# Uneven image groups, a lead of three rows on one lane, and a chunk normalised on GpSimd, in a convolution scan

**Profiler page.** The page is one execution under the profiler, slowest core; times in us unless marked ns, Lnnn a source line. Parts: engine busy times, 40 slices in busy tenths (PEclk is TensorE's granted clock), DMA queues, the critical chain, the costliest instruction groups (busy, mean ns, idle before and its releaser), DMA issues.

```text
span 2024.2 us, 28167 instructions
## 1 busy us (share of the span) xinstructions
PE 1954.2 (97%) x8806; PEld 1657.6 (82%) x8806; DVE 1789.8 (88%) x3444; ACT 1600.2 (79%) x2910; POOL 564.0 (28%) x317
## 2 busy tenths in 40 slices
PE   2699999999999999999999999999999999999998
PEld 0578888888888888888888888888888888888887
DVE  6988988889988988898999888898998888898887
ACT  7799999998989878987798889898656665666653
POOL 3122222222222222222222222222222222222223
PEclk6799999999999999999999999999999999999999
DMA  9755756665666445655565655557233423342322
GB/s 395 300 174 177 222 169 206 196 204 212 195 190 207 152 159 182 206 180 177 185 206 177 194 165 184 173 186 226 98 106 132 153 98 120 126 145 98 123 98 74
DMA packets 217508, 352.62 MB, mean 174 GB/s; under 512 B 8336, under 2 KB 200848, under 8 KB 217360
## 3 DMA queue, kind: packets, MB, share of 16 engines
q1 hardware_dynamic: 217360, 350.82, 52.8%
HBM read 232.83 MB, written 117.96 MB: 173 GB/s over the span
## 4 chain that ended last, share of the span: by engine, by line
PE 94%; DVE 2%; DMA 2%; issue 1%; ACT 1%; SPq 0%; POOLq 0%; POOL 0%; DVEq 0%; ACTq 0%
PE y_ps L463 56%; PE minus_ps L463 19%; PE one_ps L463 19%; DMA xr<-in_x 2%; DVE bn L757 1%; ACT xn L582 0%; DVE z L860 0%; DVE e L870 0%; DVE xn L938 0%; DVE z L872 0%; SPq L330 0%; DVE middle L881 0%; ACT unused L630 0%; DVE z L856 0%; DVE e L888 0%
## 5 line engine op out<-in xcount | busy, mean ns | idle before, releaser
L443 POOL TENSOR_TENSOR xr<-positive,xr 128x800 f32<-128x800 f32 (+1 forms) x292 | 545.1, 1867 | 1398.4 <-DVE middle L881 1050.2
L463 PE MATMUL y_ps<-ends,w 128*128 128x264 f32 (+3 forms) x3504 | 788.8, 382 | 2.3 <-DVE ends L895 2.3
L582 ACT ACTIVATE xn<-xr,norm 128x102 f32<-128x102 f32 x1520 | 776.4, 583 | 2.4 <-DVE norm L819 2.4
L463 PEld LDWEIGHTS y_ps<-ends,w 128*128 128x128 f32 x3504 | 658.2, 190 | 107.2 <-issue 3.9
L463 PE MATMUL y_ps<-e,w 128*128 128x264 f32 (+3 forms) x1752 | 438.6, 387 | 5.7 <-DVE e L870 4.7
L463 PE MATMUL one_ps<-middle,w 128*128 128x264 f32 (+3 forms) x1752 | 438.4, 386 | 1.5 <-ACT plus_one L594 1.3
L463 PE MATMUL minus_ps<-middle,w 128*128 128x264 f32 (+3 forms) x1752 | 437.2, 386 | 2.6 <-DVE part L832 2.6
L463 PEld LDWEIGHTS y_ps<-e,w 128*128 128x128 f32 x1752 | 329.8, 190 | 69.2 <-DVE e L870 8.0
L463 PEld LDWEIGHTS minus_ps<-middle,w 128*128 128x128 f32 x1752 | 330.7, 191 | 62.3 <-DVE part L832 3.0
L463 PEld LDWEIGHTS one_ps<-middle,w 128*128 128x128 f32 x1752 | 330.0, 190 | 62.8 <-DVE middle L881 2.1
L607 ACT ACTIVATE positive<-y_ps 128x272 f32<-128x272 f32 (+1 forms) x292 | 155.1, 531 | 282.0 <-DVE z L860 267.7
(11 more groups left out here) (67 smaller groups left out, 698.5 us busy)
## 6 DMA issues: line engine op xcount, KB each, us to landing
out<-xr SPq DMA_DIRECT2D x95, 1200.0 KB, 6.6
xr<-in_x SPq DMA_DIRECT2D x93, 1200.0 KB, 8.8
stat_in<-in_x SPq DMA_DIRECT2D x116, 900.0 KB, 5.6
xr<-in_x SPq DMA_DIRECT2D x12, 900.0 KB, 10.9
out<-xr SPq DMA_DIRECT2D x3, 400.0 KB, 3.7
xr<-in_taps SPq DMA_DIRECT2D x1, 576.0 KB, 10.1
bias_col<-in_bias SPq DMA_DIRECT2D x1, 0.5 KB, 11.4
```

Source lines behind the costliest of these rows:

```text
L443: nc.gpsimd.tensor_tensor(x_row(c, n, lo, hi), positive[lane][:, lo:hi, :], x_row(c, n, lo, hi), ALU.add).then_inc(row_final[lane], 1)
L463: return nc.tensor.matmul(bank, weight, moving, start=start, stop=stop, skip_group_check=True)
L582: last = nc.scalar.activation(rows_n, rows, ACT.Identity, scale=norm[c][:, g % 2, 0, b:b + 1], bias=norm[c][:, g % 2, 1, b:b + 1])
```

**Old kernel.**

| what | value |
|---|---|
| median of 3 runs | 2025.3 us (2024.76 to 2027.59) |
| the profiled execution: its own time / its span | 2025.94 us / 2024.2 us |
| TensorE (PE) busy | 1954.2 us (97% of the span) |
| TensorE weight load (PEld) busy | 1657.6 us (82%), beside the products |
| VectorE (DVE) busy | 1789.8 us (88%) |
| ScalarE (ACT) busy | 1600.2 us (79%) |
| GpSimd (POOL) busy | 564.0 us (28%) |
| TensorE's share of the chain that ended last | 94% |

**Task.**

```python
# x: (64, 128, 36, 100) f32, kernel: (128, 9, 1, 128), bias: (128,)
def _gn(v, G=32, eps=1e-5):          # group norm: 4 channels, all 36 x 100 pixels of an image
    g = v.reshape(B_, G, C_ // G, H_, W_)
    m = jnp.mean(g, axis=(2, 3, 4), keepdims=True)
    s = jnp.var(g, axis=(2, 3, 4), keepdims=True)
    return ((g - m) / jnp.sqrt(s + eps)).reshape(v.shape)

def step(carry, x_row):              # scan over the 36 rows of an image
    inp = x_row + carry
    out = jax.nn.relu(conv_row(inp) + bias[None, :, None])   # 9 taps along the row, padding 4
    return (out, out)

x = x + scan_rows(step, _gn(x))
```

**Patch.** The groups become 6, 8, 8 and 8 images in chain 0 and 8, 8, 9 and 9 in chain 1. Chain 0's lead grows from two to three rows; these rows are no longer split over two lanes, but run with their six images on lane 0 alone, with chain 1's `take_pieces` between them (`row_alone`). Chain 0's second chunk (rows 3 to 5) is normalised on GpSimd instead of ScalarE. Chain 1's last three rows, instead of two, are split over both lanes, with four and five images. The readings for the later groups start earlier and have a third one in every third step. Everything counted by `step` per lane is counted by `nth(lane, step)`; many slices get the group's size.

```diff
     CHAINS = (0, 1)
-    G = 8
-    GROUPS = IMAGES // (len(CHAINS) * G)
+    SIZES = ((6, 8, 8, 8), (8, 8, 9, 9))
+    assert sum(map(sum, SIZES)) == IMAGES
+    GROUPS = len(SIZES[0])
+    MOST = tuple(max(sizes) for sizes in SIZES)
+    G = max(MOST)
...
     LANES = (0, 1)
-    LEAD = 2
+    LEAD = 3
     STEPS = ROWS + LEAD
-    MIDDLE = G // 2
-    HALVES = ((0, MIDDLE), (MIDDLE, G))
+    MIDDLE = SIZES[1][-1] // 2
+    HALVES = ((0, MIDDLE), (MIDDLE, SIZES[1][-1]))
+
+    def lanes(step):
+        return LANES if step >= LEAD else LANES[:1]
 
 
     def work(lane, step):
-        if step < LEAD:
-            return (0, step) + HALVES[lane]
         if step < ROWS:
-            return (lane, step - LEAD * lane, 0, G)
+            n = step - LEAD * lane
+            return (lane, n, 0, SIZES[lane][n // H])
         return (1, step - LEAD) + HALVES[lane]
+
+
+    def nth(lane, step):
+        return step + 1 - LEAD * lane
+
+    def last_lane(step):
+        return lanes(step)[-1]
...
     def read_from(c, g, first):
         step = first
-        for j in range(2 * G):
+        for j in range(2 * SIZES[c][g]):
             for squares in (False, True):
-                while len(readings[step]) == (3 if step < H and step % R == 1 else 2):
+                while len(readings[step]) == (3 if step % R == R - 1 else 2):
                     step += 1
                 readings[step].append((c, g, j, squares))
+        assert step < H * (g - 1) + AGGREGATE + LEAD * c
 
     read_from(0, 1, LEAD + 1)
     read_from(1, 1, LEAD + 1)
     for g in range(2, GROUPS):
-        read_from(1, g, H * (g - 1) - 4)
-        read_from(0, g, H * (g - 1) + AGGREGATE - 2 * G)
+        read_from(1, g, H * (g - 2) + AGGREGATE + LEAD + 1)
+        read_from(0, g, H * (g - 2) + AGGREGATE + LEAD + 1)
 
 
 
     def norm_part(c, k, at):
-        if c == 0 and k == 1:
-            return (0, G) if at == R - 1 else (0, 0)
-        return ((0, 3), (3, 6), (6, 8))[at]
+        size = SIZES[c][k // CHUNKS]
+        return ((0, (size + 2) // 3), ((size + 2) // 3, (2 * size + 2) // 3), ((2 * size + 2) // 3, size))[at]
 
     x_view = x.rearrange("b c h w -> c b (h w)")
     out_view = out.rearrange("b c h w -> c b (h w)")
 
     def first_image(c, g):
-        return (c * GROUPS + g) * G
+        return c * sum(SIZES[0]) + sum(SIZES[c][:g])
...
-        FIRST_NORM = ((0, 2), (4, 6))
-        FIRST_NORM_1 = (0, 4)
+        FIRST_NORM = (3, 4)
...
-        WEIGHTS_BEHIND = 9
+        WEIGHTS_BEHIND = 2 * SIZES[0][0] - 5
...
+            def normalise_second(b):
+                for rows, rows_n in image_planes(0, 1, b):
+                    last = nc.gpsimd.tensor_scalar(rows_n, rows, norm[0][:, 0, 0, b:b + 1],
+                                                   norm[0][:, 0, 1, b:b + 1], ALU.mult, ALU.add)
+                last.then_inc(second_normalised, 1)
+
             clear_rows(0)
-            for b in range(G):
+            for b in range(SIZES[0][0]):
                 copy_rows(0, b)
             clear_rows(1)
-            for b in range(5):
+            copy_rows(1, 0)
+            copy_rows(1, 1)
+            pool.wait_ge(stats_step[0], STAT_STEPS)
+            for b in range(0, SIZES[0][0], 2):
+                normalise_second(b)
+                normalise_second(b + 1)
+                copy_rows(1, 2 + b // 2)
+            final(0, 0)
+            for b in range(2 + SIZES[0][0] // 2, SIZES[1][0]):
                 copy_rows(1, b)
-            final(0, 0)
-            for b in range(5, G):
-                copy_rows(1, b)
-            final(1, 0)
             for step in range(1, STEPS):
-                for lane in LANES:
+                for lane in lanes(step):
                     final(lane, step)
...
                 if step == LEAD:
                     first_averages_1()
-                middle_products(0, step)
-                middle_products(1, step)
+                for lane in lanes(step):
+                    middle_products(lane, step)
                 averages(step)
-                for lane in LANES:
+                for lane in lanes(step):
                     end_products(lane, step)
                 averages_read(step)
...
-            take_sum(1, 0, halves_1[0])
+            take_half(1, halves_1[0])
             roots(0, 0)
-            take_square_sum(1, 0, halves_1[0])
+            take_sum(1, 0, halves_1[1])
             act.wait_ge(rows_cleared, 1)
-            act.wait_ge(rows_copied, copies_by(0, G - 1))
+            act.wait_ge(rows_copied, copies_by(0, SIZES[0][0] - 1))
             act.wait_ge(stats_step[0], STAT_STEPS)
-            for first, end in FIRST_NORM:
-                normalise(0, 0, first, end).then_inc(first_norm_ready, 1)
-            take_sum(1, 0, halves_1[1])
+            normalise(0, 0, 0, FIRST_NORM[0]).then_inc(first_norm_ready, 1)
+            take_square_sum(1, 0, halves_1[1])
             act.wait_ge(weights_loaded, 32)
+            take_sum(1, 0, halves_1[2])
             take_one(0, 0)
-            take_square_sum(1, 0, halves_1[1])
-            take_one(1, 0)
-            take_half(1, halves_1[2])
+            take_square_sum(1, 0, halves_1[2])
+            take_sum(1, 0, halves_1[3])
             positive_part(0, 0)
-            take_sum(1, 0, halves_1[3])
-            positive_part(1, 0)
             take_square_sum(1, 0, halves_1[3])
             take_one(0, 1)
-            take_sum(1, 0, halves_1[4])
-            take_one(1, 1)
-            take_square_sum(1, 0, halves_1[4])
-            for j in halves_1[5:]:
-                take_half(1, j)
+            take_half(1, halves_1[4])
             positive_part(0, 1)
-            positive_part(1, 1)
+            take_half(1, halves_1[5])
+            take_one(0, 2)
+            take_half(1, halves_1[6])
+            take_half(1, halves_1[7])
+            positive_part(0, 2)
             roots(1, 0)
             act.wait_ge(rows_cleared, len(CHAINS))
-            normalise(1, 0, *FIRST_NORM_1).then_inc(first_norm_ready, 1)
+            normalise(1, 0, 0, FIRST_NORM[1]).then_inc(first_norm_ready, 1)
...
-                if n >= R:
-                    dve.wait_ge(norm_ready[c], n // R)
-                if step:
-                    dve.wait_ge(ends_ready[lane], step)
+                if c == 0 and n // R == 1:
+                    dve.wait_ge(second_normalised, SIZES[0][0])
+                elif n >= R:
+                    dve.wait_ge(norm_ready[c], n // R - (c == 0))
+                if nth(lane, step) > 1:
+                    dve.wait_ge(ends_ready[lane], nth(lane, step) - 1)
...
-                normalise_first(0, range(FIRST_NORM[lane][1], HALVES[lane][1]))
+            normalise_first(0, range(FIRST_NORM[0], SIZES[0][0]))
             dve.wait_ge(planes_written, 1)
-            for lane in LANES:
-                dve.wait_ge(first_normalised, lane + 1)
-                dve.wait_ge(first_norm_ready, lane + 1)
-                row_begins(lane, 0)
-            take_pieces(1, halves_1[0], 1, PIECES)
-            row_ends(0)
-            for lane in LANES:
-                row_begins(lane, 1)
-            take_pieces(1, halves_1[1])
-            take_pieces(1, halves_1[2])
-            row_ends(1)
-            for j in halves_1[3:7]:
-                take_pieces(1, j)
+            dve.wait_ge(first_normalised, 1)
+            dve.wait_ge(first_norm_ready, 1)
+
+
+            def row_alone(step, *pieces):
+                row_begins(0, step)
+                last_difference(0, step)
+                end_streams(0, step)
+                take_pieces(1, *pieces[0])
+                outer_outputs(0, step)
+                inner_outputs(0, step)
+                take_pieces(1, *pieces[1])
+
+            row_alone(0, (halves_1[0], 1, PIECES), (halves_1[1],))
+            row_alone(1, (halves_1[2],), (halves_1[3],))
+            row_alone(2, (halves_1[4],), (halves_1[5],))
```

More of the change, by code:

```diff
@@ L75, in sources @@
             return []
-        return [(s, max(lo, a), min(hi, b)) for s in LANES for sc, sn, a, b in [work(s, step - 1)]
+        return [(s, max(lo, a), min(hi, b)) for s in lanes(step - 1) for sc, sn, a, b in [work(s, step - 1)]
                 if sc == c and max(lo, a) < min(hi, b)]
     def readers(lane, step):
-        return [r for r in LANES if step + 1 < STEPS and lane in [s for s, _, _ in sources(r, step + 1)]]
+        return [r for r in lanes(step + 1)
+                if step + 1 < STEPS and lane in [s for s, _, _ in sources(r, step + 1)]]
     def before_next_group(c, step):
@@ L278, in place_half, with first_order @@
             latest[slot] = (c, g, j)
-        FIRST_ORDER = list(range(2 * G - 4)) + [2 * G - 4, 2 * G - 2, 2 * G - 3, 2 * G - 1]
-        FREE_ORDER = (6, 4, 5, 0, 1, 2, 3)
-        for i, j in enumerate(FIRST_ORDER):
+        def first_order(c):
+            count = 2 * SIZES[c][0]
+            return list(range(count - 4)) + [count - 4, count - 2, count - 3, count - 1]
+        for i, j in enumerate(first_order(0)):
```

(87 more changed lines are left out.)

82 lines of the change are left out of this document (44 added, 38 removed).

**After the run.** The edit hardly moved the run time (+0.21%).

The changed kernel takes 2029.55 us (median of 16 runs, 2028.43 to 2032.16), the kernel before 2025.13 us beside it: a ratio of 1.0021, with a 95% interval of 1.0013 to 1.0029. It is slower by 4.4 us, where 5 us less were forecast. The profiled execution took 2029.16 us for a span of 2027.4 us, 3.2 us more than the span before.

The account below looks back on a forecast made before the run. TensorE was taken to set the pace once both chains run: 90 us start + 1890 us full steps + 34 us tail = 2014 us, plus 5 us for ScalarE and 1 us between span and timed run: 2020 us, range 2009 to 2031.

Parts of the forecast that it names:

- TensorE's own work in the full steps stays at 1890 us: Steps with both chains, from step 3 on: 2256 image-rows before, about 2255 after, so TensorE's work there stays 1890 us.
- 5 us for ScalarE: Some 27 steps carrying readings, with ScalarE lacking slack: 0.1 to 0.5 us more each, put at 5 us.
- Two images fewer bring both forward by about 8 us: At the start: arrival of chain 0's last first-group half and start of chain 1's last pieces, each about 8 us earlier.
- gap-free work from about 90 us: At the start: TensorE works without gaps from about 90 us instead of 110.18 us, 20 us saved.
- Gap-free work began only at 110.18 us because ScalarE normalised the second chunk: Start of the kernel before: ScalarE's work on chain 0's second chunk until 108.33 us delayed TensorE; GpSimd now does it.
- The tail: After the last full step: three split rows of 9 images instead of two of 8, growing from 23.5 to about 34 us.
- The sum: Whole kernel: 90 + 1890 + 34 = 2014 us, with 5 us for ScalarE and 1 us between span and timed run: 2020 us.
- between span and timed run: Whole kernel: the timed run was put 1 us above the span.
- Its own worst case: ScalarE sets reading steps at 12.4 us, losing 18 us; start at 95 us; about 2033 us. Slower by over 0.2%: 0.14.

**Why the prediction was wrong.**

**The measured outcome and its main cause.** The change made the kernel 0.21% slower (2029.55 against 2025.13 us), where 2020 us were forecast. Call a step in which both chains have a row a full step, one row of one image an image-row, and the split rows of chain 1 at the end the tail. The earlier start is real: step 4, from which on TensorE keeps a steady pace in both kernels, begins 20.2 us earlier in the profiled executions. It is given back in three places: 9.5 us in the tail, because the third row of lead becomes a third split row at the end; 4.2 us for 5 image-rows more in the full steps; and 9.7 us because the full steps are dearer per image-row. The last of these was forecast at 5 us, and the uneven groups make nearly all of it: with eight groups of 8 and the rest of the change kept, the full steps cost 1.1 us more than before instead of 9.7 us. That alone does not make the kernel faster (2027.21 us), since the first group of 8 then starts step 4 12.6 us later than the group of 6. Taken one after the other, by the medians of the runs, the chunk on GpSimd gives 1.1 us (its interval includes no change), the lead of three with the readings moved costs 3.3 us, and the uneven groups cost 2.3 us.

**"TensorE's own work in the full steps stays at 1890 us", plus 5 us for ScalarE: the step that failed, by size and by engine.** The stretch with hardly a gap took 1899.7 us (94.74 to 1994.39 us), 4.7 us more than these 1895. The work was counted rightly only in effect: from step 3 on the full steps hold 2259 image-rows, not the forecast's 2255, but 18 of the 30 products of chain 0's row in step 3 lay before 94.74 us, so that the stretch holds the work of some 2255. The forecast scaled TensorE's step to 14 images and looked at ScalarE alone as the rival. With every reading of the later groups cut to a quarter the full steps gave back only 2.7 us. With 16 small statistics operations of VectorE cut to 4 they gave back 4.1 us, of them 2.3 us in the six steps at the first boundary between groups, where these operations stand for 1.9 us between a row's outputs and the next row's input and TensorE ran dry for 0.77 us. The two runs were not combined, and the kernel before was run with neither cut, so that these two terms add up to the loss is not shown. By place the 9.7 us are: 2.1 us in steps 4 to 29, where the shorter readings took back 1.7 us; 3.6 us at the three boundaries, which lost 7.6 us, before 4.0 us, and 3.1 us with the few small operations; and 4.0 us spread thinly. An undisturbed step of 14 images took 11.74 us, where 14/16 of the 13.377 us of before is 11.70. Which engine makes the thin part was not tried, and nor was why steps of 17 images lost 3.2 us: the smaller step is not the whole of it.

**"Two images fewer bring both forward by about 8 us; gap-free work from about 90 us": too early by 4.7 us.** The three rows that chain 0 does alone began 4.3 us earlier than its first row did before (first copy at 48.08 against 52.37 us), not 8, and from there to chain 1's last pieces lay 33.7 us, before 31.8 us. The late start comes mostly from GpSimd's clearing of chain 1's rows: with two images fewer it moved from 37.55 to 28.71 us, onto VectorE's making of the weights, where one operation took 3.46 us instead of 0.36. With the clearing held back until the weights were made, chain 0's first row began 4.1 us earlier (0.9 us of it had nothing to do with the clearing) and chain 1's first products 3.6 us earlier; step 4 gained only 2.0 us, because TensorE then met a lower granted clock (0.66 from 90 to 95 us, against 1.00 from 95 us in the changed kernel). That run took 2027.77 us, a ratio of 1.0012 to the kernel before.

**"Gap-free work began only at 110.18 us because ScalarE normalised the second chunk": a misread chain.** It named the releaser rightly and its cost wrongly. TensorE was busy with the step's end products until 108.3 us; what ScalarE's chunk held up was VectorE's next input row, and 1.87 us of that reached TensorE. The kernel before with only this chunk on GpSimd started step 3 2.0 us earlier and took 2023.88 beside 2024.94 us, an interval that includes no change.

**The tail: right.** 34 us were forecast, 33.0 us measured from the end of the last full step. A split row of 9 images took 8.91 us the first time and 7.98 us the second, before 8.37 us; 9.1 us were forecast.

**The sum.** The forecast missed by 9.5 us: 4.7 us in the start, 4.7 us in the full steps, 1.0 us less in the tail, and 1.1 us more between span and timed run. It had counted the rows that move into the tail; but what it left as won was so little that two terms off by 4.7 us each turned its sign. Its own worst case (a start at 95 us, 18 us lost to ScalarE) adds up to 2037 us, not the 2033 us that it gives; that start came about, that loss did not.

**The lead by itself loses.** With even groups, three lone rows in place of two split ones, and the readings moved with them, brought step 4 forward by 5.4 us, and cost 8.0 us in the tail and 1.1 us in the full steps. (Both runs had the chunk on GpSimd; they took 2027.21 and 2023.88 us.)

**What to carry to other kernels.**

When a start is moved forward, ask how much work is done by then, and price what is left at the pace of the stage where it will now be done. A smaller tile shortens the bottleneck's step nearly in proportion, but the other engines' fixed operations stay, so add up each engine's step at the smallest tile, once for a usual step and once for the fullest one. A link in the chain of waits that ends last is not worth its own length: here ScalarE's 5.48 us were worth 2.0 us, about the 1.87 us for which the bottleneck was idle behind them, so look that idle time up first.

**What the hardware showed.**

A GpSimd clearing of 128x5508 elements held up a VectorE `tensor_scalar` from SBUF to SBUF: 3.46 us while the clearing ran (28.71 to 33.40 us), 0.36 us without it, and it ended just after the clearing did, at 33.61 us. By the Trainium skill's page "SBUF — State Buffer", section "Who interferes with whom", an instruction of this kind can take the port pair that VectorE shares with GpSimd, and whichever comes second waits for the whole instruction; the two numbers agree. VectorE's `bn` pieces were not held up: where the clearing came later (30.18 to 34.87 us), four of them took 2.21 and 2.15 us beside it, and 2.21 us without one.

An earlier product can be a slower one. With the clearing held back, six products of 128x272 took 2.94 us from 91.17 us on, at a granted clock of 0.66 (90 to 95 us, a mean over both levels), after 15 us in which TensorE had been busy for 6.45 us. In the changed kernel the same six took 1.62 us from 94.74 us on, at 1.00 (95 to 100 us, the upper level, 2.4 GHz), after 15 us with 7.36 us of work. Why the clock rose where it did is not shown.
